# Transposing the gated heads by DMA in an eight-core AdaLN block, with four places for modulation rows and later gate spreading

### What does this kernel compute?

```python
mod = (_silu(L0_c) @ L0_wmod).reshape(L0_c.shape[0], 6, 1, -1)
sa, ca, ga, sb, cb, gb = (mod[:, i] for i in range(6))
ga = (2 * (ga >= 0) - 1) * jnp.maximum(jnp.abs(ga), 0.25)   # gb likewise
h = _layernorm(x) * (1 + ca) + sa
# attention: q, k, v = h @ Wq, h @ Wk, h @ Wv in 8 heads of 128
scores = einsum('bhnd,bhmd->bhnm', q, k) / sqrt(128) * decay   # decay = gamma_h ** (n - m), n >= m
ret = normalise_per_head(scores @ v)
x = x + ga * ((silu(h @ W_G) * ret) @ W_O)
h = _layernorm(x) * (1 + cb) + sb
hidden = h @ W1 + b1                                           # 1024 -> 4096
q = hidden + (cos(th) * wr + sin(th) * wi) * wi * sin(th + 0.1 * hidden) * 0.1
x = x + gb * (relu(q) @ W2 + b2)                               # 4096 -> 1024
```

### Which lines change?

1. Each gated head [128, 4 x 128] is transposed by one DMA (`gated_transposed`, SyncE's queue) from `gated` straight into `gT`, in place of four identity products, a PSUM bank and a copy by ScalarE.
2. The rows of `wmod_T` for sb and cb have four places (0, 1, 8, 9; the last two lie in `hpre`) instead of two, those of gb six places instead of three; the columns are summed at other points of the program: cb 0 to 3 in the head steps of t = 2, cb 4 to 7 and gb 0 to 3 in the v/g stage of t = 3, gb 4 to 7 in the head steps of t = 3.
3. The second gate is clamped at block 4 and spread at block 9 of the feed-forward part, and `gbb2` is made at block 20.
4. `x2` rows 4 to 7 have places of their own, are loaded at the start of the last head stage and normalised at blocks 5 to 8 of the feed-forward part, not loaded and normalised at its blocks 20 to 26. Half of `w2` quarter 1 is issued before that, the other half behind it.
5. In the start, c is loaded as one row (4 KB), spread by TensorE and passed through Silu from PSUM, where a DMA had spread it (512 KB); `ones` is written by GpSimd; the sine of the quantum phases and the first head weights come earlier; wv has 3 left halves centred by VectorE and 5 by ScalarE (4 and 4).

```diff
...
@@ -58,7 +56,7 @@
     slot, nth, behind = [], [], {}
     count, last = [0] * 8, [None] * 8
     for i in range(len(STREAM)):
-        s = i % 8 if i < N_EARLY else (i - N_EARLY) % 4 if i < N_X + 4 else (i - N_X) % 2
+        s = i % 8 if i < N_EARLY else (i - N_EARLY) % 4 if i < N_X + 8 else (i - N_X) % 2
         slot.append(s)
         nth.append(count[s])
         if last[s] is not None:
@@ -76,10 +74,9 @@
         place[("wo", k)] = k if k < 4 else k + 4
     for nm in ("sb", "cb"):
         for k in range(8):
-            place[(nm, k)] = k % 2
+            place[(nm, k)] = (0, 1, 8, 9)[k % 4]
     for k in range(8):
-        place[("gb", k)] = k % 3
-    place[("b2", 0)] = 2
+        place[("gb", k)] = (2, 3, 0, 1, 0, 1, 8, 9)[k]
     table, count = {}, [0] * 12
     for key, slot in place.items():
         table[key] = (slot, count[slot])
...
@@ -400,12 +394,19 @@
                         sync.dma_start_transpose(hT_of(tt)[:, :, c * 128:(c + 1) * 128], hpre[:, c, :]
                                                  ).then_inc(s_tr[c], 16)
 
+                def gated_transposed(n):
+
+                    sync.wait_ge(s_gated, n + 1)
+                    if n % 8 == 0 and n >= 16:
+                        wait_full(sync, ("wo", n // 8 - 2, 7))
+                    sync.dma_start_transpose(
+                        gT[(n // 8) % 2][:, n % 8, :].rearrange("p (c d) -> p c d", c=4),
+                        gated[n % 3][:, :, :].rearrange("p c d -> p (c d)")).then_inc(s_gtr[n % 3], 16)
+
                 def first_x(c):
                     sync.dma_start(x0[c][:, :], X_h[c * 128:(c + 1) * 128, :]).then_inc(s_x0[c], 16)
 
-                first_x(0)
-                sync.dma_start(silu_r[:, :], c_h.to_broadcast([128, D])).then_inc(s_crow, 16)
-                for c in range(1, 4):
+                for c in range(4):
                     first_x(c)
                 for key in STREAM[:N_EARLY]:
                     issue(key)
@@ -418,8 +419,12 @@
                 sync.wait_ge(s_qdone, 1)
                 for n in range(3):
                     res_load(n)
+                for n in range(2):
+                    gated_transposed(n)
                 for c in range(4):
                     issue(("x", 8 + c))
+                for n in range(2, 8):
+                    gated_transposed(n)
                 wait_full(sync, ("k", 7))
                 sync.wait_ge(s_wod, len(WO_DVE))
                 sync.wait_ge(s_wop, len(WO_POOL))
@@ -427,19 +432,35 @@
                 for c in range(4):
                     issue(("x", 12 + c))
                 for g in range(8):
+                    if g >= 2:
+                        gated_transposed(6 + g)
                     res_store(g)
+                for n in (14, 15):
+                    gated_transposed(n)
                 wait_full(sync, ("k", 15))
                 transposed(3)
                 for i in range(4):
                     issue(("x2", i))
                 for g in range(8):
+                    if g >= 2:
+                        gated_transposed(14 + g)
                     res_store(8 + g)
+                for n in (22, 23):
+                    gated_transposed(n)
                 wait_full(sync, ("k", 23))
                 transposed(4)
-                for g in range(16):
+                for i in range(4, 8):
+                    issue(("x2", i))
+                for g in range(8):
+                    if g >= 2:
+                        gated_transposed(22 + g)
                     res_store(16 + g)
+                for n in (30, 31):
+                    gated_transposed(n)
+                for g in range(8):
+                    res_store(24 + g)
                 for t in range(NT):
-                    if t < 3:
+                    if 1 <= t < 3:
                         for c in range(4):
                             issue(("x2", 4 * t + 4 + c))
                     for m in range(8):
...
                     centre_right(k)
...
@@ -531,36 +553,50 @@
                 row_load("sb", 0)
                 gpsimd.wait_ge(s_wop, WO_POOL.index(1) + 1)
                 row_load("sb", 1)
-                for k in range(2, 8):
-                    summed("sb", k - 2)
+                def hpre_free(tt):
+                    for c in range(4):
+                        gpsimd.wait_ge(s_tr[c], 16 * (tt - 1))
+
+                hpre_free(2)
+                for k in range(2, 4):
+                    row_load("sb", k)
+                for k in range(4, 8):
+                    summed("sb", k - 4)
                     row_load("sb", k)
                 for k in range(8):
-                    summed("sb" if k < 2 else "cb", (k - 2) % 8)
+                    if k == 2:
+                        hpre_free(3)
+                    summed("sb" if k < 4 else "cb", k + 4 if k < 4 else k - 4)
                     row_load("cb", k)
-                summed("cb", 6)
-                row_load("gb", 0)
-                summed("cb", 7)
-                row_load("gb", 1)
                 wait_full(gpsimd, ("wo", 1, 7))
-                row_load("gb", 2)
-                for k in range(3, 8):
-                    summed("gb", k - 3)
+                for k in range(2):
                     row_load("gb", k)
-                summed("gb", 5)
-                row_load("b2", 0)
+                for k in range(2, 4):
+                    summed("cb", k + 2)
+                    row_load("gb", k)
                 wait_full(gpsimd, ("vg", 3, 7))
                 for dk in range(8):
                     w1_block(0, dk)
+                for k in range(4, 6):
+                    summed("gb", k - 2)
+                    row_load("gb", k)
                 wait_full(gpsimd, ("vg", 3, 15))
                 for dk in range(8):
                     w1_block(1, dk)
+                hpre_free(4)
+                for k in range(6, 8):
+                    row_load("gb", k)
+                gpsimd.dma_start(gbb2[:, :], b2_h.to_broadcast([128, D])).then_inc(s_b2, 16)
                 for h in range(8):
                     wait_full(gpsimd, ("q", 24 + h))
                     w1_block(2, h)
                     wait_full(gpsimd, ("k", 24 + h))
                     w1_block(3, h)
-                gpsimd.wait_ge(s_cons, ITEM[("x2", 3)] + 1)
-                w2_quarter(1)
+                for f in range(4):
+                    w2_block(1, f)
+                gpsimd.wait_ge(s_cons, ITEM[("x2", 7)] + 1)
+                for f in range(4, 8):
+                    w2_block(1, f)
                 gpsimd.wait_ge(s_gated, 32)
                 w2_quarter(0)
                 wait_full(gpsimd, ("wo", 3, 7))
...
@@ -628,7 +664,7 @@
 
                 def gate_rows(i):
 
-                    t = 1 if i == 0 else 3
+                    t = 1 if i == 0 else 4
                     tensor.wait_ge(s_diag, i + 1)
                     tensor.wait_ge(s_mask, 8 * t)
                     tensor.wait_ge(s_ktm, 8 * t)
@@ -670,8 +706,6 @@
                         wait_copied(tensor, ("vg", 0, 12))
                     if n == 8:
                         tensor.wait_ge(s_rowc, 2)
-                    if n == 24:
-                        tensor.wait_ge(s_rowc, 4)
                     if n > 0:
...
@@ -720,20 +754,12 @@
                             mm = tensor.matmul(out, qring[n % 3][:, c, :], st, start=False, stop=True)
                     mm.then_inc(s_av, 1)
 
-                def gated_T(n):
-                    p = take(("gT", n))
-                    tensor.wait_ge(s_gated, n + 1)
-                    for c in range(4):
-                        mm = tensor.matmul(p[:, c * 128:(c + 1) * 128], gated[n % 3][:, c, :], id_bf[:, :],
-                                           start=True, stop=True)
-                    mm.then_inc(sem_full(("gT", n)), 1)
-
                 def out_proj(t, g):
                     c, half = g // 2, g % 2
                     p = take(("wo", t, g))
                     if g == 0:
-                        for h in range(8):
-                            wait_copied(tensor, ("gT", 8 * t + h))
+                        for i in range(3):
+                            tensor.wait_ge(s_gtr[i], 16 * len(range(i, 8 * t + 8, 3)))
                         if t == 0:
                             tensor.wait_ge(s_wod, len(WO_DVE))
                             tensor.wait_ge(s_wop, len(WO_POOL))
...
-                        gated_T(n0 + 4)
                         kv(n0 + 7)
                     elif j == 3:
                         av(n0 + 7)
-                        gated_T(n0 + 5)
-                    elif j == 5:
-                        gated_T(n0 + 6)
-                    elif j == 9:
-                        gated_T(n0 + 7)
 
                 def w2_part(p, m, fks, first, last):
                     c, half = m // 2, m % 2
...
                         if t == 1 and j == 11:
-                            tensor.wait_ge(s_ones, 16)
                             gate_rows(0)
```

(100 more changed lines are left out.)

36 lines of the change are left out of this document (9 added, 27 removed).

### What did one profiled run look like?

How to read it: one execution, slowest core, us unless ns; L and a number is a source line. 1 busy time by engine, 2 the same in 40 slices (tenths; PEclk the granted TensorE clock), 3 DMA queues, 4 the chain that set the end, 5 groups by cost and what they waited for, 6 DMA issues and landing times.

```text
span 894.2 us, 13504 instructions; the slowest of 8 cores (880.8 to 894.2 us)
## 1 busy us (share of the span) xinstructions
PE 793.5 (89%) x4152; PEld 376.3 (42%) x4152; DVE 520.3 (58%) x1031; ACT 325.2 (36%) x753; POOL 96.3 (11%) x152
## 2 busy tenths in 40 slices
PE   1469789899959995998899699999999999999997
PEld 1124444355425542544344244444444444444443
DVE  5485859888637764467675305775337743377432
ACT  2234585377616751367422400443003340034100
POOL 4127001300000012312102000000000000000000
PEclk9989999999979996999999799999999999999999
DMA  8999934563294469999959805213222132200022
GB/s 261 239 345 195 274 122 142 140 202 100 91 242 124 129 136 188 158 183 200 167 149 209 144 1 158 77 48 71 71 70 71 48 71 71 77 19 1 24 72 71
DMA packets 71350, 115.42 MB, mean 129 GB/s; under 512 B 30704, under 2 KB 31088, under 8 KB 71280
## 3 DMA queue, kind: packets, MB, share of 16 engines
q1 hardware_dynamic: 51984, 69.75, 26.9%
q0 software_dynamic: 18576, 44.57, 25.5%
q10 hardware_dynamic: 720, 0.24, 0.1%
HBM read 114.53 MB, written 16.78 MB: 147 GB/s over the span
## 4 chain that ended last, share of the span: by engine, by line
PE 60%; DMA 15%; DVE 13%; issue 7%; ACT 4%; SPq 1%; DVEq 0%; POOL 0%; ACTq 0%; POOLq 0%
PE pb L765 25%; PE pb L811 22%; PE pb L660 6%; DMA slot<-wmod_T 5%; DMA row<-wmod_T 4%; PE pb L741 4%; DMA slot<-x_scratch 3%; DVE row L1162 2%; ACT junk L912 2%; DVE chain L1231 1%; DVE gated L1248 1%; DMA xres<-L_attn_X 1%; DMA wk<-Wk_by_head 1%; DMA x_scratch<-xres 1%; PE pb L649 1%
## 5 line engine op out<-in xcount | busy, mean ns | idle before, releaser
L765 PE MATMUL pb<-w2q,act 128*128 128x512 bf16 x1024 | 223.3, 381 | 9.7 <-DVE t L1372 9.7
L811 PE MATMUL pb<-hT,w1q 128*128 128x512 bf16 x1024 | 225.5, 381 | 3.9 <-DVE t L1372 3.9
L1043 ACT ACTIVATE u<-pb,be_c 128x512 bf16<-128x512 f32 x128 | 87.8, 688 | 232.5 <-PE pb L811 216.5
L765 PEld LDWEIGHTS pb<-w2q,act 128*128 128x128 bf16 x1024 | 100.5, 98 | 132.1 <-issue 12.4
L811 PEld LDWEIGHTS pb<-hT,w1q 128*128 128x128 bf16 x1024 | 100.2, 98 | 125.3 <-issue 7.1
L1372 DVE SCALAR_TENSOR_TENSOR t<-u,ap_c,pb 128x512 f32<-128x512 bf16 x128 | 95.5, 746 | 43.4 <-ACT u L1043 42.0
L1387 DVE TENSOR_TENSOR t<-pb,gb 128x512 f32<-128x512 f32 x32 | 22.1, 692 | 150.0 <-PE pb L765 150.0
L660 PE MATMUL pb<-hT,wq 128*128 128x512 bf16 x256 | 62.4, 388 | 16.4 <-DVE qring L1204 13.6
L1376 DVE TENSOR_SCALAR act<-t,vecs_sb 128x512 bf16<-128x512 f32 x128 | 62.4, 487 | 13.7
L660 PE MATMUL pb<-hT,wk 128*128 128x512 bf16 x256 | 61.7, 385 | 2.0 <-DVE xres L1260 2.0
L741 PE MATMUL pb<-wo,gT 128*128 128x512 bf16 x256 | 60.5, 379 | 2.5 <-DVE wo L1177 1.4
(11 more groups left out here) (133 smaller groups left out, 819.8 us busy)
## 6 DMA issues: line engine op xcount, KB each, us to landing
row<-wmod_T POOLq DMA_DIRECT2D x32, 512.0 KB, 6.0
slot<-wmod_T SPq DMA_DIRECT2D x16, 512.0 KB, 19.9
xres<-L_attn_X SPq DMA_DIRECT2D x32, 256.0 KB, 4.7
x_scratch<-xres SPq DMA_DIRECT2D x32, 256.0 KB, 3.8
slot<-x_scratch SPq DMA_DIRECT2D x16, 512.0 KB, 6.7
w1q<-L_ffn_W POOLq DMA_DIRECT2D x32, 256.0 KB, 14.9
w2q<-L_ffn_W POOLq DMA_DIRECT2D x32, 256.0 KB, 15.4
xres<-x_scratch SPq DMA_DIRECT2D x32, 256.0 KB, 3.2
```

The costliest lines, as they stand in the source:

```text
L765: mm = tensor.matmul(p[:, :], act[:, fk, c * 128:(c + 1) * 128], w2[fk // 8][:, fk % 8, half * 512:(half + 1) * 512], start=(first and fk ...
L811: mm = tensor.matmul(p[:, :], w1[q][:, dk, f * 128:(f + 1) * 128], hT0[:, dk, :], start=(dk == 0), stop=(dk == 7))
L1043: scalar.activation(u_b[n % 2][:, :], bank(key)[:, :], AF.Sin, bias=be_c[:, fk:fk + 1], scale=0.1).then_inc(s_sin, 1)
```

### How fast was the old version?

| what | value |
|---|---|
| median of 3 runs | 892.65 us (892.28 to 919.71) |
| profiled execution, its own time | 895.77 us |
| span of the profiled (slowest) core | 894.2 us |
| spans of the 8 cores | 880.8 to 894.2 us |
| granted TensorE clock, mean by core | 0.971 to 0.978 |
| PE busy (matmul) | 793.5 us, 89% |
| DVE / ACT / POOL busy | 520.3 / 325.2 / 96.3 us |
| DMA moved, mean rate | 115.42 MB, 129 GB/s |
| chain that ended last | PE 60%, DMA 15%, DVE 13%, issue 7%, ACT 4% |

### What was predicted before the run?

The prediction took TensorE to bound the kernel, but for three long holes waiting for VectorE. Its terms, 26 + 5 + 7 + 3 - 9 = 32 us won, gave 861 us, with a range of 845 to 883 us.

### Faster or slower?

Change in run time: -1.1%.

The changed kernel takes 883.36 us (median of 4 runs, 882.26 to 884.21) against 893.33 us for the kernel before on the same chip; the ratio is 0.9889, 95% interval 0.9874 to 0.9903. It is faster by 1.1%, some 10 us, where 32 us were forecast. In the profiled execution the cores' spans are 876.0 to 881.1 us (880.8 to 894.2 before).

A forecast was written before the change was run, and what follows sets the result against it.

The forecast's parts named there:

- 9 us charged for the last head stage: Last head stage: 2 MB of x2 rows and eight transposes join full DMA engines on one in-order queue; 9 us lost.
- 26 of 30.6 us counted as won: Three TensorE waits (heads of tile 2, second gate's spreading, feed-forward x2 rows) go; 26 of their 30.6 us won.
- 5 us of clock: After a hole TensorE runs slowly for a while; three holes less give back an estimated 5 us.
- The fear that gb 2 and 3 come late: Some of the 10.9 us hole before the second gate's spreading may stay, as gb 2 and 3 await cb 4 and 5.
- 7 us for the transposes taken off TensorE: Head stages: 32 heads no longer transposed on TensorE, 0.22 us each, give 7 us.
- 3 us for the start: Start of the kernel: it sheds a 512 KB spreading transfer, for about 3 us.
- The other side: Transposes hold up loads and stores in SyncE's queue; 32 heads stall 2 us each, costing 64 us, ending near 916 us.

### Why was the prediction wrong?

The forecast was 861 us; the changed kernel took 883.36 us, at the far end of the range of 845 to 883 us and just outside it, and the gain was 1.1% where over 2% was given a chance of 0.78.

**The main cause.** In the last head stage (q, k and retention of t = 3, with the output projection of t = 2) DMA transposes stand in SyncE's in-order queue ahead of the stores and loads of the residual, while the DMA engines are full with the loads of W1. That stage went from 51.7 to 76.5 us, and this took 25 of the 33 us that TensorE had won by its start. The proof is one kernel in which two things differ from the changed one: W1 is issued only behind the four transposes of `hpre` and the last rows of gb, and the last eight gated heads are transposed on TensorE. It brought the stage back to 51.9 us and the kernel to 0.9665 of the kernel before (0.9626 to 0.9703), against 0.9889 for the change as made; the difference is 0.0224 times 893 us, 20 us. The DMA engines were as full in that kernel's stage (share 1.04, 211 GB/s) as in the changed one's (1.07, 204 GB/s), so the load alone is not the cause; what stands in front of the residual in its queue is.

**Two sorts of transposes, each enough.** The four transposes of `hpre` took 5.3 us on the queue before and 26 us after, since W1 is now issued with them, at 311 us, and not 16 us behind them. The eight transposes of gated heads need about 20 us each to land under W1 (medians of 19.3 to 22.6 us), and residual stores issued right behind them took as long (19.9 and 21.7 us). With W1 and the gb rows moved out of the way and the gated heads still by DMA, the stage was 69.6 us and the ratio 0.9891, no better than the change as made, since tile 0 grew from 87.1 to 95.1 us. With the gated heads on TensorE and W1 left where it was, the stage was 70.2 us and the ratio 0.9969. Against the 51.9 us with neither, each alone costs about 18 us in this stage and both together 25 us. With the gated transposes moved to ScalarE's queue instead, they still took 22.6 us to land, but the stores 8.1 us: the stage fell from 74.3 to 64.4 us, and with those eight on TensorE to 59.9 us. So most of their cost is the place in the queue; the last 4.5 us are theirs wherever they are issued.

**The step that failed: 9 us charged for the last head stage.** The prediction saw the stage's full DMA engines (share 1.03) and one residual load of 11.42 us, and charged 9 us for the eight gated transposes and the early x2 rows together. The stage lost 24.8 us. Three things were missed in that term. One is that GpSimd's loads of W1 had been held back by the very hole that the change removes, and would now meet the `hpre` transposes. One is that the time of a transpose was taken from the whole run before, 4.1 us as the median of 24 `hpre` transposes, while a gated one under W1, of half the size, took 19.3 to 21.9 us. One is the clock: behind the new holes of 9.0 and 4.3 us eight products took 3.57 us each time, against 1.73 us in steady work, which is the lower of TensorE's two levels (1.2 and not 2.4 GHz), and the granted clock over the stage was 0.85 (1.00 before), so that 334 products kept it busy for 56.7 us where 344 had taken 50.4 us.

**Three holes: 26 of 30.6 us counted as won, and 5 us of clock.** The change takes away three waits of TensorE: 10.0 us in the heads of t = 2 (modulation rows), 10.9 us ahead of the spreading of the second gate, and 9.7 us ahead of the w2 products (x2 rows). The first two were counted about rightly. The heads of t = 2 became 9.9 us shorter and the v/g stage of t = 3 16.2 us. Of these 26.1 us, 3.75 us is the spreading of the gate, which only moved, and 2.6 us the gated transposes (with the heads left on TensorE the two stages took 52.1 and 31.1 us, not 50.5 and 30.1); 19.7 us are left for two holes of 20.9 us and the clock behind them. The fear that gb 2 and 3 come late did not come true. The third hole went too (9.7 to 2.1 us), and yet tile 0 took 87.1 us and not 85.7. The gate's spreading is now there (1.9 us), and residual stores and loads, which landed in 3.1 and 3.3 us before, took 7.7 and 7.8 us. Twelve blocks of W2 are now issued at 429 us, just ahead of them; that these are the reason was not tried. Still the early x2 rows pay: with both sorts of transposes out of the way, loading them late again raised the ratio from 0.9765 to 0.9846. The 5 us of clock did not show in the changed kernel: the cores' mean granted clock was 0.969 to 0.977 in its profiled execution, against 0.971 to 0.978 before, since new holes came for the old. In the kernel with both causes taken away it was 0.982 to 0.990.

DMA issues in tile 0 before the change:

```profile
x_scratch<-xres SPq DMA_DIRECT2D x9, 256.0 KB, 3.1
...
xres<-L_attn_X SPq DMA_DIRECT2D x7, 256.0 KB, 3.3
```

and after it:

```profile
x_scratch<-xres SPq DMA_DIRECT2D x9, 256.0 KB, 7.7
xres<-L_attn_X SPq DMA_DIRECT2D x7, 256.0 KB, 7.8
```

**7 us for the transposes taken off TensorE.** About right for the 24 heads outside the last stage, as far as it can be told: with the last eight heads on TensorE in both, TensorE came to the last head stage at 321.9 us with the other 24 by DMA and at 329.9 us with all on TensorE. That is 8 us, where 24 times 0.22 us is 5.3 us. But 1.8 of the 8 us lie in the start, which took 155.1 to 158.1 us in kernels that share it. And most of the rest lies in the heads of t = 1 and the v/g stage of t = 2, which took 85.9 us with DMA and 90.2 us without, while the kernel before took 86.7 us there with its heads on TensorE as well: some other part of the change costs about 3.5 us there, and it stays open which. For the last eight the sign was wrong: they cost 18 us (69.6 less 51.9 us).

**3 us for the start.** It gave 5.4 us up to the heads of t = 1. The gated transposes have no visible part in that, as this stretch took 157.0 us in the changed kernel and 156.9 us with all heads on TensorE; the single steps of the start were not tried alone.

**The other side** was told as 2 us for each of 32 heads in SyncE's queue, 916 us. The mechanism, transposes that hold up loads and stores in that queue, was the right one, but it cost only in the stage where W1 is loaded: the heads of t = 2 took 50.5 us with DMA transposes and 52.1 us without.

**What the whole came to.** The kernel with both causes taken away gains 3.35%, 30 us, near the 32 us that were forecast. That does not bear out the single terms: the 9 us charged for the last head stage came to nothing there, tile 0 was 4.8 us longer than before in place of 9.7 us shorter, and the start and the second hole's stage gave more than was counted.

Two sentences of the Trainium skill bear on this. Its page "DMA: Bandwidth & Descriptors", section "Queues, rings and completion order", says that each DMA engine takes the descriptors of one ring in ring order; the landings agree with that, a store behind a transpose at 19.9 us and, with the transposes in another queue, at 8.1 us. The section "Issuing engines are not separate DMA queues" of the same page says that issuing from several engines saves only the issuing sequencer's time; here moving the transposes to ScalarE's queue saved more: the stores' time from issue to landing fell from 19.9 to 8.1 us, and the stage from 74.3 to 64.4 us.

### What carries over to other kernels?

A hole often holds back a bulk load on another queue. Before removing it, look at what that queue issues next and what it will then meet, and place the load by a wait of its own and not by luck. Take the time of a transfer from the stage where it will run, with its neighbours in flight, and keep small transfers on which the compute waits out of an in-order queue behind slow ones. Where two causes each suffice, undoing one shows next to nothing, so undo them together before you acquit either.

### What did the runs show of the hardware that was not expected?

- Four DMA transposes of [128, 1024] bf16 held their queue for 5.3 us before the change, with the DMA share at 0.70, and for 5.9 to 6.9 us with W1 behind them; issued with W1's loads beside them, for 24 to 34 us, a single one for up to 12.0 us on the slowest core and 16.8 us on another. It is the issuing that stands still, and not the landing alone.
- With W1 in flight a transpose of a 128x512 bf16 tile landed after 19.3 us, and a plain load of 256 KB after 14.6 us. The Trainium skill, "Advanced Engine Details and Errata", section "X-Bar Transpose (TRN2)", says that transposes on this chip are as fast as regular DMAs. Over the whole changed kernel the medians agree (3.5 us for the 256 KB transposes of `hpre`, 5.0 us for residual loads of 256 KB); the landing times under W1, the wait in the queue included, do not, as the slower tile there has half the bytes.
- The changed kernel's DMA page counts 48081 packets under 512 B; with all gated heads on TensorE again it is 30673, so the 32 small transposes are 544 such packets each. Whether it is their number that makes them slow beside large loads was not tried.
